# Both scan directions in one pipeline, and attention in bands of heads

### Which function is being tuned?

```python
# row attention: s = 128 rows, 4 heads of 32 channels; the keys of a row share its mask
q = (x @ Wq * C ** (-0.5)).reshape(n, s, s, H, C)
k = (x @ Wk).reshape(n, s, s, H, C)
v = (x @ Wv).reshape(n, s, s, H, C)
dpa = jnp.einsum('nsqhc,nsvhc->nsqvh', k, q)
bias = 1000000000.0 * (mask - 1.0)
dpa = dpa + bias[:, None, :, :, None]
attention = jax.nn.softmax(dpa + (x @ Wb)[:, None], axis=3)
out = jnp.einsum('nsqvh,nsvhc->nsqhc', attention, v)
out = out * jax.nn.sigmoid(x @ Wu + bu).reshape(n, s, s, H, C)
out = (out.reshape(n, s, s, H * C) @ Wo + bo) * mask[..., None]

# _mamba, once forward and once on the flipped tokens: 16384 tokens, 128 channels, 16 states
xc, z = jnp.split(x @ in_w.T, 2, axis=-1)
xc = silu(causal_conv(xc, conv_w) + conv_b)
dt, Bm, Cm = jnp.split(xc @ x_w.T, [DT_RANK, DT_RANK + D_STATE], axis=-1)
dt = jax.nn.softplus(dt @ dt_w.T + dt_b)
dA = jnp.exp(dt[..., None] * A)
dBx = dt[..., None] * Bm[:, :, None, :] * xc[..., None]
h = dA_t * h + dBx_t                       # over the tokens
y = jnp.einsum('bds,bs->bd', h, C_t)
y = (y + xc * D) * jax.nn.silu(z)
return y @ out_w.T
```

### Which lines change?

In attention, queries, keys and gates are projected for four rows at once; scores are four products, one for each head, on 32 partitions; the negated scores are used with their minimum; ScalarE takes one exponential for each head, with the minimum as bias and the sum accumulated; the turns of the exponentials are plain matmuls against the identity; weighted values come out with channels on the partitions, 32 for each head, and the inverted sums are spread the same way by four more matmuls. The output turn is gone, and GpSimd adds the output bias. In the scan, the two blocks become one with 32 chunks, so that the preparation of the first backward chunk runs in the last forward one. The backward direction makes B products for 10 states on VectorE and 6 on GpSimd, none on ScalarE, and needs no turned x and no columns of B; its projection of z and a few other steps sit one unit elsewhere.

```diff
-LAG = 6
+LAG = 5
@@ attention_rows, TensorE
-                nc.tensor.matmul(ps_s[:, j % 2, :, :], lhsT=kT[:, k, j * 128:(j + 1) * 128],
-                                 rhs=qd[:, k, j, :, :], start=True, stop=True).then_inc(scored, 1)
+                for h in range(HEADS):
+                    ins = nc.tensor.matmul(ps_s[:, h, 0:128], lhsT=kT[band[h], k, tile(j)], rhs=qT[band[h], k, tile(j)],
+                                           start=True, stop=True)
+                ins.then_inc(scored, 1)
...
-                nc.tensor.matmul(ps_v[:, 0:256], lhsT=xg[0:D + 1, k, j * 128:(j + 1) * 128], rhs=wvu[:, :],
-                                 start=True, stop=True).then_inc(vu_made, 1)
+                nc.tensor.matmul(ps_v[:, 0:128], lhsT=xg[0:D, k, tile(j)], rhs=wvu[0:D, 0:128],
+                                 start=True, stop=True).then_inc(v_made, 1)
...
-                    ins = nc.tensor.transpose(ps_t[:, h * 128:(h + 1) * 128], ex[:, j % 2, h, :], c.ident[:, :])
+                    ins = nc.tensor.matmul(ps_t[:, tile(h)], lhsT=ex[:, j % 2, h, :], rhs=c.ident[:, :],
+                                           start=True, stop=True)
...
-                    ins = nc.tensor.matmul(o_v[:, h, :], lhsT=exT[:, j % 2, h * 128:(h + 1) * 128],
-                                           rhs=va[:, j, h, :], start=True, stop=True)
+                    nc.tensor.matmul(ps_o[band[h], 0:128], lhsT=va[:, j, band[h]], rhs=exT[:, j % 2, tile(h)],
+                                     start=True, stop=True)
+                for h in range(HEADS):
+                    ins = nc.tensor.matmul(ps_o[band[h], 128:256], lhsT=rs[:, j % 2, h:h + 1].to_broadcast([128, HC]),
+                                           rhs=c.ident[:, :], start=True, stop=True)
                 ins.then_inc(o_made, 1)
-            def turn_output(r, j):
-                pe.wait_ge(scaled, r + 1)
-                need(pe, o_taken, r)
-                nc.tensor.transpose(o_t, og2[:, j % 2, :], c.ident[:, :]).then_inc(o_turned, 1)
@@ attention_rows, ScalarE
-                for h in range(HEADS):
-                    p = slice(HC * h, HC * (h + 1))
-                    ins = nc.scalar.activation(qd[p, k, :, h, :], ps_p[p, :].rearrange("p (j v) -> p j v", j=GR),
-                                               ACT.Copy, scale=SCALE)
+                nc.scalar.activation(qT[:, k, :], ps_p[:, :], ACT.Copy, scale=-SCALE).then_inc(q_taken, 1)
...
-                nc.scalar.activation(ex[:, j % 2, :, :], sc[:, j, :, :], ACT.Exp).then_inc(exped, 1)
+                for h in range(HEADS):
+                    ins = nc.scalar.activation(ex[:, j % 2, h, :], sc[:, j, h, :], ACT.Exp, bias=mn[:, j, h:h + 1],
+                                               scale=-1.0, accum_out=tot[:, j % 2, h:h + 1])
+                ins.then_inc(exped, 1)
@@ the scan
-BY_V = (0, 1, 4, 7, 8, 11, 13, 15)
-BY_A = (3, 5, 9, 12)
+BY_VECTOR = ((0, 1, 4, 7, 8, 11, 13, 15),
+             (0, 1, 3, 4, 6, 8, 9, 11, 12, 14))
+BY_SCALAR = ((3, 5, 9, 12), ())
...
-        for way in range(2):
-            scan_direction(nc, c, nd, k, way, y_scratch, rows[way], split[way])
+        state_scan(nc, c, nd, k, y_scratch, rows, split)
...
+            for _, step in prepare(forward):
+                step(forward, 0, 0)
+            for w in (forward, backward):
+                chunk(w, w.start, 0, first=True)
+                chunk(w, w.start + 1, 1)
+                with eng.Fori(1, NC // 2 - 1) as i:
+                    chunk(w, 2 * i + w.start, 0)
+                    chunk(w, 2 * i + (w.start + 1), 1)
+                chunk(w, w.start + NC - 2, 0)
+                chunk(w, w.start + NC - 1, 1, last=True)
```

More of the change, by code:

```diff
@@ L490, in step @@
                 if has(0):
[L491 to L500, removed]
+                    values(r, j, k)
+                if pair is not None:
+                    if j == 1:
+                        project_q(g + 1, 1 - k, pair)
+                    if j == 2:
+                        project_k(g + 1, 1 - k)
+                    if j == 3:
+                        project_u(g + 1, 1 - k)
+            project_q(0, 0, 0)
+            project_k(0, 0)
+            project_u(0, 0)
             row_steps(pe, step)
@@ new lines, in add_output_bias, with group @@
+            def add_output_bias(r, j):
+                pool.wait_ge(masked, r + 1)
+                xr = c.x[:, bass.ds(r, 1), :].rearrange("p a d -> p (a d)")
+                nc.gpsimd.tensor_tensor(xr, xr, bm[:, j, :], ALU.add).then_inc(biased, 1)
+            def group(g):
+                for j in range(GR):
+                    scale_bias(g * GR + j, j)
+                for j in range(GR):
+                    add_output_bias(g * GR + j, j)
+            group(0)
+            with pool.Fori(1, NG) as g:
+                group(g)
@@ L617, in step @@
                     exponentiate(r - 1, (j - 1) % GR)
-                if pair is not None and j in (2, 3):
-                    take(g + 1, 1 - k, j - 2)
+                if j == 0 and has(0) and not (isinstance(g, int) and g == 0):
+                    take_u(g, k)
+                if pair is not None and j == 2:
+                    take_q(g + 1, 1 - k)
+                if pair is not None and j == 3:
+                    take_k(g + 1, 1 - k)
                 if has(2):
@@ L622, in step @@
                 if has(0):
-                    values(r, j)
-                if has(4):
-                    take_output(r - 4, j)
-            act.wait_ge(ones_set, 2)
-            take(0, 0, 0)
-            take(0, 0, 1)
+                    take_values(r, j)
+            take_q(0, 0)
+            take_k(0, 0)
+            take_u(0, 0)
             row_steps(act, step)
@@ L934 @@
 RING = 4
-C_RING, B_RING, DECAY_RING, TURN_RING = 4, 2, 4, 2
+C_RING, B_RING, TURN_RING = 4, 2, 2
 DECAY_AHEAD, INJECT_AHEAD, SCALE_AHEAD, LAG_SUM = 3, 2, 3, 4
-BY_V = (0, 1, 4, 7, 8, 11, 13, 15)
-BY_A = (3, 5, 9, 12)
-BY_D = tuple(sorted(BY_V + BY_A))
-BY_G = tuple(s for s in range(STATES) if s not in BY_D)
+BY_VECTOR = ((0, 1, 4, 7, 8, 11, 13, 15),
+             (0, 1, 3, 4, 6, 8, 9, 11, 12, 14))
+BY_SCALAR = ((3, 5, 9, 12), ())
 NC = T // TC
@@ L1066, in state_space_stage, with __init__, of, upto @@
             norm_stage(nc, c, "ss_n", 1.0, 1e-6, evacuate, keep=keep)
-        for way in range(2):
-            scan_direction(nc, c, nd, k, way, y_scratch, rows[way], split[way])
-def scan_direction(nc, c, nd, k, way, y_scratch, rows, split):
-    back = way == 1
-    N = "sb_" if back else "sf_"
-    U = STATES
-    NV, NG_, NA, ND = len(BY_V), len(BY_G), len(BY_A), len(BY_D)
+        state_scan(nc, c, nd, k, y_scratch, rows, split)
+class Way:
+    def __init__(self, back, by_v, by_a, before):
+        self.back, self.v, self.a, self.before = back, by_v, by_a, before
+        self.start = before.start + NC if before is not None else 0
+        self.d = tuple(sorted(by_v + by_a))
+        self.g = tuple(s for s in range(STATES) if s not in self.d)
+        self.decay_ring = 4 if len(self.d) % 4 == 0 else 5
+    def of(self, n):
+        return self.before if isinstance(n, int) and self.before is not None and n <= self.start else self
+    def upto(self, units, n, each=1):
+        w = self.of(n)
+        per = len(units(w)) // each
+        done = NC * (len(units(w.before)) // each) if w.before is not None else 0
+        return n * per + (done - w.start * per)
+    def past(self, units, n, s, ring):
+        r, size = units(self).index(s), ring(self)
+        if r >= size:
+            return n * STATES + units(self)[r - size] + 1
+        w = self.before if isinstance(n, int) and n == self.start else self
+        if w is None:
+            return 0
+        last = [units(w)[q] for q in range(len(units(w))) if q % ring(w) == r]
+        return (n - 1) * STATES + last[-1] + 1 if last else 0
+def state_scan(nc, c, nd, k, y_scratch, rows, split):
+    U = STATES
+    forward = Way(False, BY_VECTOR[0], BY_SCALAR[0], None)
+    backward = Way(True, BY_VECTOR[1], BY_SCALAR[1], forward)
+    ALL = 2 * NC
+    V, A, DEC, G = (lambda w: w.v), (lambda w: w.a), (lambda w: w.d), (lambda w: w.g)
+    assert forward.a and not backward.a
     with ExitStack() as ctx:
         def sb(name, shape, dt=F32):
-            return ctx.enter_context(nc.sbuf_tensor(N + name, shape, dt))
+            return ctx.enter_context(nc.sbuf_tensor("s_" + name, shape, dt))
         def sem(name):
-            return c.sem(N + name)
+            return c.sem("s_" + name)
         ns = sb("n", [128, 2, TC + 2 * PAD])
@@ new lines, in after, with base, run, chunk @@
+        def after(w, n, par, s, nxt):
+            return (w, n, par, s) if s < U else (nxt, n + 1, 1 - par, s - U)
+        def base(m):
+            return (ALL - 1 - m) * TC if m >= NC else m * TC
+        def run(eng, unit, prepare=lambda w: (), tail=lambda w: (), own=lambda w: ()):
+            def chunk(w, n, par, first=False, last=False):
```

(188 more changed lines are left out.)

454 lines of the change are left out of this document (210 added, 244 removed).

### What did one profiled run look like?

The page is one execution under the profiler, slowest core; times in us unless marked ns, Lnnn a source line. Parts: engine busy times, 40 slices in busy tenths (PEclk is TensorE's granted clock), DMA queues, the critical chain, the costliest instruction groups (busy, mean ns, idle before and its releaser), DMA issues. The chain is left out here.

```text
span 2881.2 us, 39692 instructions
## 1 busy us (share of the span) xinstructions
PE 2554.3 (89%) x9720; PEld 1331.6 (46%) x9720; DVE 2243.6 (78%) x2423; ACT 1903.6 (66%) x3872; POOL 1942.7 (67%) x1102
## 2 busy tenths in 40 slices
PE   7899999957559999999999869999999999998598
PEld 7566666724324343443443324444444444446422
DVE  4465665660639999999999939899899899995599
ACT  7566665643658788787787748777777777775221
POOL 3232332330339999999999948898898899894255
PEclk9899999969679999999999989999999999998799
DMA  3000000000246666766676636666666666660022
GB/s 62 10 9 7 9 9 9 6 1 0 46 131 228 222 230 226 225 227 227 218 225 231 223 118 217 207 220 223 205 213 222 207 213 220 219 207 20 17 55 46
DMA packets 168089, 404.30 MB, mean 140 GB/s; under 512 B 64614, under 2 KB 69195, under 8 KB 168012
## 3 DMA queue, kind: packets, MB, share of 16 engines
q1 hardware_dynamic: 149580, 395.02, 43.3%
q10 hardware_dynamic: 18432, 8.39, 1.2%
HBM read 370.84 MB, written 24.12 MB: 137 GB/s over the span
## 5 line engine op out<-in xcount | busy, mean ns | idle before, releaser
L1499 POOL TENSOR_TENSOR sb_hc<-sb_h,sb_cc 128x1024 f32<-128x1024 f32 x256 | 602.4, 2368 | 90.5 <-PE sb_py L1259 79.0
L1499 POOL TENSOR_TENSOR sf_hc<-sf_h,sf_cc 128x1024 f32<-128x1024 f32 x256 | 601.3, 2364 | 53.0 <-PE sf_py L1259 33.0
L1259 PE MATMUL sf_py<-sf_hc,ident 128*128 128x512 f32 x1024 | 496.5, 611 | 0.0
L1259 PE MATMUL sb_py<-sb_hc,ident 128*128 128x512 f32 x1024 | 493.4, 608 | 0.5 <-DVE sb_yo L1544 0.5
L1580 DVE TENSOR_TENSOR_SCAN sf_h<-sf_dA,sf_state,sf_pu 128x1024 f32<-128x1024 f32 x192 | 446.3, 2339 | 19.0 <-PE sf_pu L1237 7.8
L1580 DVE TENSOR_TENSOR_SCAN sb_h<-sb_dA,sb_state,sb_pu 128x1024 f32<-128x1024 f32 x192 | 444.7, 2336 | 9.3 <-ACT sb_dA L1409 1.2
L575 POOL TENSOR_TENSOR ar_sc<-ar_sc,ar_mx 128x512 f32<-128x512 f32 x128 | 154.8, 1209 | 351.6 <-DVE ar_mx L516 351.6
L1259 PEld LDWEIGHTS sf_py<-sf_hc,ident 128*128 128x128 f32 x1024 | 179.4, 191 | 203.5 <-issue 201.3
L1259 PEld LDWEIGHTS sb_py<-sb_hc,ident 128*128 128x128 f32 x1024 | 178.3, 190 | 201.8 <-issue 194.2
L1409 ACT ACTIVATE sf_dA<-sf_dt,ss_A 128x1024 f32<-128x1024 f32 x192 | 219.1, 1143 | 1.4 <-issue 1.2
L1409 ACT ACTIVATE sb_dA<-sb_dt,ss_A 128x1024 f32<-128x1024 f32 x192 | 219.1, 1143 | 0.9
(11 more groups left out here) (312 smaller groups left out, 5116.2 us busy)
## 6 DMA issues: line engine op xcount, KB each, us to landing
sf_cc<-rows_scratch SPq DMA_DIRECT2D x256, 512.0 KB, 4.5
sb_cc<-rows_scratch SPq DMA_DIRECT2D x256, 512.0 KB, 4.2
sf_bb<-rows_scratch SPq DMA_DIRECT2D x64, 512.0 KB, 5.4
sb_bb<-rows_scratch SPq DMA_DIRECT2D x64, 512.0 KB, 5.1
sf_n<-n_scratch SPq DMA_DIRECT2D x32, 258.0 KB, 5.4
sb_n<-n_scratch SPq DMA_DIRECT2D x32, 258.0 KB, 5.3
y_scratch<-sf_yo SPq DMA_DIRECT2D x16, 512.0 KB, 5.4
sb_yf<-y_scratch SPq DMA_DIRECT2D x16, 512.0 KB, 6.2
```

The source lines that it names most:

```text
L1259: ins = nc.tensor.matmul(p_y[:, hf], lhsT=c.ident[:, :], rhs=hc[:, s % RING, hf], start=(s == 0), stop=(s == U - 1))
L1499: nc.gpsimd.tensor_tensor(hc[:, s % RING, :], h[:, s % RING, :], cc[:, s % C_RING, :], ALU.mult).then_inc(read, 1)
```

### How fast was the old version?

| what | value |
|---|---|
| time, median of 3 | 2875.82 us (2871.61 to 2888.48) |
| the profiled execution | 2882.99 us, its span 2881.2 us |
| granted TensorE clock, mean | 0.947 |
| busy: TensorE, VectorE, ScalarE, GpSimd | 2554.3, 2243.6, 1903.6, 1942.7 us |
| backward product with C, GpSimd, 256 times | 2368 ns each |
| backward scans, VectorE, 192 and 64 times | 2336 and 2335 ns each |
| backward product with B on VectorE, 128 times | 1216 ns each |
| backward product with B on GpSimd, 64 times | 2368 ns each |

### Faster or slower?

Change in run time: -2.8%.

| | before | changed |
|---|---|---|
| time, median of 4 runs each | 2875.18 us | 2796.97 us (2792.54 to 2798.47) |
| profiled execution, its span | 2882.99, 2881.2 us | 2796.6, 2794.8 us |
| busy: TensorE, VectorE, ScalarE, GpSimd | 2554.3, 2243.6, 1903.6, 1942.7 us | 2481.1, 2251.5, 1783.2, 1924.8 us |

The ratio is 0.9716, with a 95% interval of 0.9686 to 0.9747: the change makes the kernel faster by 78 us between the medians, 82 us by the ratio.

The account below looks back on a forecast made before the run. The prediction took attention as bound by TensorE and the changed backward direction as limited by GpSimd; -45 - 42 + 20 = -67 us gave near 2810 us, predicted as 2812 us, range 2745 to 2945 us.

Parts of the forecast that it names:

- attention: Attention in front of the scan: banded products mostly overlap, with some waits where the shape changes, -45 us.
- the joint of the two scan directions: Scan, between forward and backward: VectorE's 34.66 us wait before its first backward operation and the restart go, -42 us.
- the backward direction: Backward scan: GpSimd becomes the limit at 53.8 us; with waiting a chunk takes 55.7 us, +20 us over sixteen.
- +1.4 us a row one after the other: Attention row: net cost of all new and removed TensorE work if nothing overlaps, +1.4 us a row.
- full overlap: Attention: four bands run together, 2.07 us of the 24 records' 2.76 us go, a row falls by 0.67 us.
- the plain turns: Attention row: turns of the exponentials as plain matmuls, 8 x 0.115 = 0.92 us, +0.49 us a row.
- the product for the values: Attention row: half the value columns go, -0.23 us a row.
- the third projection: Attention row: a third projection adds work on TensorE, +0.23 us a row.

### Why was the prediction right in its direction, and which of its terms missed?

The forecast was 2812 us (2745 to 2945) and faster with a chance of 0.62; measured were 2796.97 us. Its sum was -45 us for attention, -42 us for the joint of the two scan directions and +20 us for the backward direction. Measured one by one they are -33, -36 to -40 and -13 us. That the total came within 15 us is in part luck: attention was counted 12 us too good and the backward direction 33 us too bad.

- **The joint: held, and the largest single gain.** With the two directions in separate blocks again, and all else of the change kept, the kernel took 2837.32 us, 40 us more. In the trace the time from the last forward scan to the first backward scan fell from 50.9 to 3.6 us, since the first backward chunk is prepared inside the last forward one; 6.6 us came back in the forward part.
- **The backward direction: this step missed, in sign too.** It read a chunk of before as 54.5 us from 600 us of trace, found GpSimd as the new limit at 53.8 us of work, and added 1.9 us of waiting. GpSimd did become the fullest engine: 218.90 of 220 us busy. But the waiting is only about 0.6 us, so a chunk takes 54.4 us, and the chunk of before, over all 255 steps from scan to scan, takes 55.0 us. VectorE's waits for TensorE's spread of B went from 29.5 to 0.7 us in 500 us. The new split, with the steps that moved with it, was measured by putting it into the kernel that had only the new attention: 2850.53 us became 2837.32 us, 13 us gained in place of 20 lost. About 11 us of it lie in the chunks and 3 us in a shorter restart, where VectorE waited 1.9 us in place of 3.1 us for the first spread of B and no longer 1.2 us for the first decay. With the old split three engines were busy for 89 to 97% of the time and waited for each other; with the new one GpSimd and VectorE are at 99 and 98%.
- **Attention: the bands do overlap, but the gain was smaller than forecast.** The changed attention alone gave 33 us (20 to 46 us), where 45 us were forecast. The sum had +1.4 us a row one after the other, of which up to 2.07 us come back where four bands run together, and left open whether they do. They do: the eight records of the weighted values take 0.24 us in bands and 0.98 us on the whole array, and without that overlap the kernel took 84.5 us more. The Trainium skill, "TensorE: Matmul & The Clock Gate", Part 3, says that products on distinct groups of 32 rows or columns run at once and gives 3.07 times for four row groups of 512 columns; the trace agrees that they run at once, with a factor of 4.1 for fp32 in column bands, while the scores in row bands went from 0.92 to 0.43 us, a factor of 2.1.
- **Attention, the terms that were sized too low.** Per row, all 24 banded records take 1.00 us and not the 0.69 us of a full overlap; the plain turns 1.09 us and not 0.92 (between whole-array products they take 0.89); the product for the values 0.42 us and not 0.28; the output product 0.36 us where it took 0.16 from start to start before. That is 0.8 us a row. One term went the other way: the third projection was to cost 0.23 us a row and cost nothing, since the wait for ScalarE's copies of the queries went with the change. So at full clock a row fell by 0.14 us on average, not by the 0.67 us of four bands together. "TensorEngine Tiling (Array Packing)" of the Trainium skill, Key Properties, says that a change of the tiling mode drains TensorE; the longer steps beside banded records agree with it, and no run here takes the drain apart from other causes.
- **The clock was no term of the sum, and it is part of the gain.** In the traces the average row went from 3.74 to 3.52 us, 28 us in all. About 10 us of that are TensorE's clock: the kernel before was granted half of it twice, for 13.7 us each, in the midst of attention, and the changed one was not.
- **The plain turns were counted as a mere cost of 0.49 us a row; that missed what they hold up.** In the kernel before they are a cost: alone they made it 31 us slower. In the changed kernel they are what makes the banded attention pay: with transposes in their place TensorE, busy without a gap, was granted 0.50 (1.2 GHz) through the whole of attention, and the kernel took 3025.9 us. With transposes and, besides, the weighted values on the whole array, 0.74 us more of work in each row, the clock was 1.00 again and the time 2814.91 us. "TensorE: Matmul & The Clock Gate" of the Trainium skill, Part 4, says that transposes do not count as busy for the clock the way other matmuls do. The 0.50 agrees with that, but transposes alone do not explain it: the kernel before has five a row and was granted 0.96. Nor do bands alone, which beside plain turns ran at 1.00. Only the two together kept the clock down, and why is open.

The main causes of the 78 us are then these: the joint 40 us, the attention 33 us, and the backward split 13 us. They sum to 86 us because the attention is taken by the ratio to the kernel before and the others between medians; by ratios alone they are 36, 33 and 13 us, 82 us in all, between medians alone 40, 25 and 13 us, 78 us in all, and the kernel before itself scatters from 2871.61 to 2888.48 us.

### What carries over to other kernels?

Small products can be packed into bands of the array even in fp32, but they gave back less than a full overlap, and three other steps of the row took 0.5 us longer beside them than was counted: price a row by steps measured beside banded products. And look at the granted clock of the stretch before counting the gain: an engine that shows as 100% busy with transposes and banded products can sit at half its clock, and then a plain matmul, which takes about twice as long as a transpose at an equal clock, is the cheaper turn. Where two passes of one pipeline follow each other, the drain and refill between them is visible as one long wait on the limiting engine, and preparing the second pass inside the first returns nearly all of it. When work moves from a crowded set of engines onto one that becomes full, price the new limit near its busy time and take the old period from first to last over the whole stage.

### What did the runs show of the hardware?

- With four plain matmuls as turns in a row of attention the granted clock, at 0.50 since 74 us, was back at 1.00 from 105 us on. With four transposes in their place it stayed at 0.50 from 75 to 832 us, with TensorE busy for 679.91 us of the 680 us of attention. With the weighted values on the whole array besides, 0.74 us more a row, it was 1.00 again. The kernel before had five transposes a row and a clock of 0.96.
- In fp32, eight records of 128 columns on four column bands took 0.24 us against 0.98 us on the whole array, a factor of 4.1; eight on row bands took 0.43 us, against 0.92 us for the two records of 512 columns that they replace.
- A transpose takes 0.11 us from start to start (0.43 us for four) and a plain turn, with its two records, 0.22 us between whole-array products and 0.27 us between banded ones.
- GpSimd products of 128x1024 kept 2.36 us each with the engine 99% busy and VectorE 98% busy beside it.
